# Projection stage of a decoder layer: head sums streamed into one open PSUM bank, and turns interleaved by chunk with a later sequence's products

**Trace summary.** How to read it: one execution, slowest core, us unless ns; L and a number is a source line. 1 busy time by engine, 2 the same in 40 slices (tenths; PEclk the granted TensorE clock), 3 DMA queues, 4 the chain that set the end, 5 groups by cost and what they waited for, 6 DMA issues and landing times. The chain is left out here.

```text
span 2082.9 us, 30434 instructions
## 1 busy us (share of the span) xinstructions
PE 1669.1 (80%) x9645; PEld 1283.6 (62%) x9646; DVE 1459.3 (70%) x4412; ACT 785.2 (38%) x1561; POOL 434.0 (21%) x334
## 2 busy tenths in 40 slices
PE   5988732899999568887265899999989654999996
PEld 3665632899999534544224466655666454899996
DVE  6667588888888458885677789988894324456665
ACT  4345395344444344443022433453333320333331
POOL 1222201445454000000001222213232000122221
PEclk8767755789988677766677899999999855999998
DMA  7623344213222221100220000000000050766662
GB/s 182 172 77 91 112 178 159 45 43 62 59 45 48 76 64 41 31 30 12 60 67 0 2 2 11 12 12 0 11 11 11 10 176 24 230 199 192 194 193 61
DMA packets 188407, 156.44 MB, mean 75 GB/s; under 512 B 109873, under 2 KB 165364, under 8 KB 186906
## 3 DMA queue, kind: packets, MB, share of 16 engines
q1 hardware_dynamic: 180762, 133.27, 22.2%
q0 software_dynamic: 7552, 22.03, 3.3%
HBM read 123.28 MB, written 41.42 MB: 79 GB/s over the span
## 5 line engine op out<-in xcount | busy, mean ns | idle before, releaser
L2273 ACT ACTIVATE expert_hT<-expert_h_bank,expert_b1s 128x128 f32<-128x128 f32 x320 | 91.3, 369 | 191.2 <-PE expert_h_bank L2245 191.2
L2245 PE MATMUL expert_h_bank<-expert_xT,expert_w1s 128*128 128x128 f32 x1280 | 152.2, 278 | 0.0
L2245 PEld LDWEIGHTS expert_h_bank<-expert_xT,expert_w1s 128*128 128x128 f32 x1280 | 148.4, 194 | 0.5
L2257 PE MATMUL expert_o_bank<-cross_w_all,expert_hT 128*128 x640 | 144.6, 379 | 0.0
L1803 POOL TENSOR_TENSOR dec_fo<-dec_fo,keep_x_all 128x1024 f32<-128x1024 f32 x8 | 21.6, 2699 | 552.3 <-ACT dec_fo L1699 552.3
L2257 PEld LDWEIGHTS expert_o_bank<-cross_w_all,expert_hT 128*128 128x128 f32 x640 | 118.6, 190 | 14.5
L1570 PE MATMUL dec_r_bank<-dec_xfT,dec_w 128*128 128x512 f32 x256 | 113.9, 603 | 6.6 <-ACT dec_xfT L1712 6.6
L1593 PE MATMUL dec_o_bank<-dec_w,dec_hid 128*128 128x256 f32 x512 | 111.9, 379 | 0.8 <-ACT dec_hid L1718 0.8
L348 DVE SCALAR_TENSOR_TENSOR qkv_conv<-qkv_pre,qkv_taps,qkv_conv 128x512 f32<-128x512 f32 x144 | 96.1, 740 | 15.3 <-ACT qkv_conv L307 15.3
L1593 PEld LDWEIGHTS dec_o_bank<-dec_w,dec_hid 128*128 128x128 f32 x512 | 97.2, 190 | 14.8 <-ACT dec_hid L1718 1.6
L250 PE MATMUL qkv_mm_bank<-qkv_xt,qkv_w 128*128 128x512 f32 x192 | 94.5, 651 | 12.1 <-DMA qkv_xt<-in_x_T 11.5
(11 more groups left out here) (444 smaller groups left out, 4140.7 us busy)
## 6 DMA issues: line engine op xcount, KB each, us to landing
expert_w1s<-in_L_ffn_W SPq DMA_DIRECT2D x40, 1024.0 KB, 5.7
toeplitz<-in_fir_pad SPq DMA_DIRECT2D x8, 1024.0 KB, 13.5
qk_T<-qkv_act POOLq DMA_DIRECT2D x32, 256.0 KB, 5.5
long_toep<-toeplitz SPq DMA_DIRECT2D x8, 1024.0 KB, 4.6
delta_kq<-qk_T SPq DMA_DIRECT2D x32, 256.0 KB, 3.3
cross_w_all<-in_L_ffn_W SPq DMA_DIRECT2D x8, 1024.0 KB, 10.7
expert_b2s<-in_L_ffn_b SPq DMA_DIRECT2D x40, 128.0 KB, 3.4
qkv_xt<-in_x_T SPq DMA_DIRECT2D x8, 512.0 KB, 4.7
```

The lines of the kernel that those rows point to most:

```text
L2245: mm = nc.tensor.matmul(hb[par][i][:, m * P:(m + 1) * P], w1s[:, slot, k, f:f + P], xT[:, par, k], start=(k == 0), stop=(k == KD - 1))
L2257: mm = nc.tensor.matmul(ob[par][:, 0:D], hT[:, par, k], w2f[:, bass.ds(e * (HT * D) + k * D, D)], start=(k == 0), stop=(k == HT - 1))
L2273: ins = nc.scalar.activation(hT[:, par, f], hb[par][i][:, m * P:(m + 1) * P], ACT.Gelu, bias=b1s[:, slot, f:f + 1])
```

**Starting point.**

| what | value |
|---|---|
| time, median of 3 runs | 2077.36 us (2070.48 to 2092.58) |
| the profiled execution: its own time, its span | 2084.57 us, 2082.9 us |
| mean granted TensorE clock | 0.818 of full speed |
| busy over the whole span | PE 1669.1 us (80%), DVE 1459.3 (70%), ACT 785.2 (38%), POOL 434.0 (21%) |
| first product of the projection stage | at 11.55 us |
| stores of the blocks of sequences 0 to 7 issued at | 63.20, 94.03, 125.12, 155.96, 186.84, 214.55, 242.34, 259.97 us |
| first transfer of the next stage issued | at 263.90 us |
| 32 matmuls of square sums of one sequence | 6.99 us |
| copy of one sequence's blocks | 2 instructions of 384 and 378 ns |
| TensorE and granted clock, 40 to 60 us | 10.23 us busy, clock 0.53 |
| TensorE and granted clock, 80 to 100 us | 18.67 us busy, clock 0.60 |
| TensorE and granted clock, 180 to 200 us | 20.00 us busy, clock 0.80 |

**Reference program.**

```python
def _L0_attn_ref(hidden_states, Wq, Wk, Wv, Wb, conv_q_w, conv_k_w, conv_v_w, fir_short_w, fir_long_w, mlp_w1, mlp_b1, mlp_w2, mlp_b2, gate_log_temp, o_norm_w, Wo):
    ...
    def l2norm(x):
        return x * jax.lax.rsqrt(jnp.sum(x * x, -1, keepdims=True) + 1e-06)
    ...
    q = jax.nn.silu(causal_dwconv(x @ Wq, conv_q_w)).reshape(b, l, NH, DK)
    k = jax.nn.silu(causal_dwconv(x @ Wk, conv_k_w)).reshape(b, l, NH, DK)
    v = jax.nn.silu(causal_dwconv(x @ Wv, conv_v_w)).reshape(b, l, NH, DV)
    beta = jax.nn.sigmoid(x @ Wb)
    delta_out, _S = delta_rule_chunkwise(jnp.transpose(q, (0, 2, 1, 3)), jnp.transpose(k, (0, 2, 1, 3)), jnp.transpose(v, (0, 2, 1, 3)), jnp.transpose(beta, (0, 2, 1)))
    delta_out = jnp.transpose(delta_out, (0, 2, 1, 3))
    vf = v.reshape(b, l, NH * DV)
    fir_short = causal_dwconv(vf, fir_short_w.reshape(NH * DV, FIR_S)).reshape(b, l, NH, DV)
    fir_long = causal_dwconv(vf, fir_long_w.reshape(NH * DV, FIR_L)).reshape(b, l, NH, DV)
    ...
x = _layernorm(x + _L0_attn_ref(x, ...), axis=-1)
x = _layernorm(x + _L0_xattn_ref(x, ctx_768, ...), axis=-1)
x = _layernorm(x + _L0_ffn_ref(x, ...), axis=-1)
```

**Modification.** The sums of squares and the gate's products are no longer made per chunk of tokens. For each sequence they are matmuls over all 512 tokens, with 96 columns of weights (3 kinds x 8 sequences x 4 heads) of which all but a few are zero; they all add into one PSUM bank that stays open over all sequences, so that each sequence adds to its own rows. After the last sequence ScalarE copies the bank, TensorE turns it with 4 transposes, and VectorE writes `raw`. The squares move from GpSimd to ScalarE. The order of the work changes on all engines: TensorE turns one chunk of sequence t-2 ahead of each of the first four products of sequence t, makes the square sums after the fifth, then the sixth product, the gates and the blocks; ScalarE and VectorE follow in the same order, and the short filter of t-1 comes after the convolution of t. The short output is turned in two banks instead of one. The sync queue's program is the same, but for where the zeroed rows are filled. What is left out of the diff is moved or re-indented only.

```diff
+    NR = 3 * B * NH
...
-        wb = sc.sb("wb", [P, KD, NH])
+        wb = sc.sb("wb", [P, KD, 2 * NR])
-        headsel = sc.sb("headsel", [P, 2])
+        headsel = sc.sb("headsel", [P, 2 * NR])
+        stat = keep["fl_all"][:].rearrange("p t e -> p (t e)")[0:NR, 0:S]
...
         act = sc.sb("act", [P, 2, 6, FIRS - 1 + S])
-        sq = sc.sb("sq", [P, 4, S])
+        room = keep["do_all"][:].rearrange("p t e -> p (t e)")
+        sq = room[:, 0:8 * S].rearrange("p (a j s) -> p a j s", a=2, j=4)
...
-        small = [sc.ps(f"small{i}") for i in range(2)]
         kvb = [sc.ps(f"kv{i}") for i in range(2)]
-        fsb = sc.ps("fs")
-        own = [fsb[:, 0:256], kvb[1][:, 0:256]]
+        fsb = [sc.ps(f"fs{i}") for i in range(2)]
+        own = [fsb[1][:, 0:256], kvb[1][:, 0:256]]
 
...
-                sp.dma_start(wb[:], d["L0_attn_Wb"].rearrange("(k p) n -> p k n", p=P)).then_inc(w_in, 16)
+                sp.wait_ge(rows_set, 2)
+                sp.dma_start(wb[:, :, NR - NH:NR], d["L0_attn_Wb"].rearrange("(k p) n -> p k n", p=P)).then_inc(w_in, 16)
...
-                sp.dma_start(headsel[:], d["c_headsel"]).then_inc(w_in, 16)
+                sp.dma_start(headsel[:, NR - 2:NR], d["c_headsel"]).then_inc(w_in, 16)
...
-                    at_least(pe, raw_ev, u - 1)
-                    for c in range(NC):
-                        for k in range(KD):
-                            mm = nc.tensor.matmul(small[par][:, c * NH:(c + 1) * NH], xt[:, par, k, c * P:(c + 1) * P],
-                                                  wb[:, k], start=(k == 0), stop=(k == KD - 1))
...
+
+                def gates(u, par, n):
+                    for k in range(KD):
+                        mm = nc.tensor.matmul(statb[0:NR], wb[:, k, NR - NH - u * NH:2 * NR - NH - u * NH], xt[:, par, k],
+                                              start=(u == 0 and k == 0), stop=False)
                     mm.then_inc(beta_done, 1)
 
-                def turns(u, par, n):
-                    pe.wait_ge(silu_done, u * 6 + 6)
-                    pe.wait_ge(fs_done, u * 2 + 2)
-                    at_least(pe, own_ev, u)
-                    for c in range(NC):
-                        at_least(pe, v_ev, u * 4 + (c - 1))
-                        for j in range(4):
-                            mm = nc.tensor.transpose(kvb[c % 2][:, j * P:(j + 1) * P],
...
-                        mm.then_inc(kv_done, 1)
-                        at_least(pe, fs_ev, u * 4 + c)
-                        for j in range(KD):
-                            o = (c % 2) * D + j * P
-                            mm = nc.tensor.transpose(fsb[:, o:o + P], fsf[:, par, j, c * P:(c + 1) * P], ident[:])
-                        mm.then_inc(fst_done, 1)
+                def turn(u, par, n, c):
+                    at_least(pe, v_ev, u * 4 + (c - 1))
+                    for j in range(4):
+                        mm = nc.tensor.transpose(kvb[c % 2][:, j * P:(j + 1) * P],
...
+                    mm.then_inc(kv_done, 1)
+                    at_least(pe, fs_ev, u * 4 + (c - 1))
+                    for j in range(KD):
+                        mm = nc.tensor.transpose(fsb[c % 2][:, j * P:(j + 1) * P], fsf[:, par, j, c * P:(c + 1) * P], ident[:])
+                    mm.then_inc(fst_done, 1)
+
+                def squares(u, par, n):
+                    pe.wait_ge(sq_done, u + 1)
+                    for j in range(4):
+                        at = NR - 2 - (1 + j // 2) * B * NH - (j % 2) * 2
+                        mm = nc.tensor.matmul(statb[0:NR], headsel[:, at - u * NH:at - u * NH + NR], sq[:, par, j],
+                                              start=False, stop=(u == B - 1 and j == 3))
+                    mm.then_inc(ss_done, 1)
+
+                def blocks(u, par, n):
                     pe.wait_ge(fs_ev, u * 4 + 4)
                     pe.wait_ge(v_ev, u * 4 + 4)
-                    pe.wait_ge(sq_done, u + 1)
-                    for c in range(NC):
-                        for j in range(4):
-                            o = 16 + (j // 2) * 16 + c * NH + (j % 2) * 2
-                            mm = nc.tensor.matmul(small[par][:, o:o + 2], sq[:, j, c * P:(c + 1) * P], headsel[:],
-                                                  start=True, stop=True)
-                    mm.then_inc(ss_done, 1)
                     for c in range(NC):
...
-                pipeline(pe, B, [(2, turns), (0, products)])
+                for t in range(B + 2):
+                    old, new = (t - 2, t % 2, (t - 2) // 2), (t, t % 2, t // 2)
+                    if t >= 2:
+                        pe.wait_ge(silu_done, (t - 2) * 6 + 6)
+                        pe.wait_ge(fs_done, (t - 2) * 2 + 2)
+                        at_least(pe, own_ev, t - 2)
+                    if t < B:
+                        pe.wait_ge(x_in[t % 2], (t // 2) * 16 + 16)
+                    for m in range(6):
+                        if t >= 2 and m < NC:
+                            turn(*old, m)
+                        if t < B:
+                            product(*new, m)
+                        if t >= 2 and m == NC:
+                            squares(*old)
+                    if t < B:
+                        gates(*new)
+                    if t >= 2:
+                        blocks(*old)
+                pe.wait_ge(stat_ev, 1)
+                for c in range(NC):
+                    mm = nc.tensor.transpose(bank[0][:, c * NR:(c + 1) * NR], stat[:, c * P:(c + 1) * P], ident[0:NR, 0:NR])
+                mm.then_inc(stat_turned, 1)
...
+                def square(u, par):
+                    act_e.wait_ge(silu_done, u * 6 + 4)
+                    nc.scalar.activation(sq[:, par], act[:, par, 0:4, FIRS - 1:], ACT.Square).then_inc(sq_done, 1)
+
...
-                pipeline(act_e, B, [(1, silu), (2, copy_turned), (0, copy_out)])
+                for t in range(B + 2):
+                    if t >= 2:
+                        at_least(act_e, k_out[t % 2], (t - 2) // 2 * 16)
+                    if 1 <= t <= B:
+                        at_least(act_e, own_done, t - 2)
+                        at_least(act_e, qk_out[(t - 1) % 2], (t - 1) // 2 * 64)
+                        silu(t - 1, (t - 1) % 2, 0)
+                    for m in range(6):
+                        if 1 <= t <= B and m:
+                            silu(t - 1, (t - 1) % 2, m)
+                        if t >= 2 and m < NC:
+                            copy_turned(t - 2, t % 2, m)
+                        if t < B:
+                            copy_out(t, m)
+                    if 1 <= t <= B:
+                        square(t - 1, (t - 1) % 2)
+                    if t >= 2:
+                        copy_blocks(t - 2, t % 2)
+                act_e.wait_ge(ss_done, B)
+                nc.scalar.activation(stat, statb[0:NR], ACT.Copy).then_inc(stat_ev, 1)
...
-                def copy_turned(u, par, n):
-                    at_least(dve, fs_out[par], n * 16)
-                    for c in range(NC):
-                        dve.wait_ge(fst_done, u * 4 + (c + 1))
-                        nc.vector.tensor_copy(fst[:, par, c],
-                                              fsb[:, (c % 2) * D:(c % 2 + 1) * D]).then_inc(fs_ev, 1)
-                    dve.wait_ge(ss_done, u + 1)
-                    dve.wait_ge(beta_done, u + 1)
-                    for j in range(3):
-                        ins = nc.vector.tensor_copy(raw[:, j, :, bass.ds(u * NH, NH)],
-                                                    small[par][:, j * 16:(j + 1) * 16].rearrange("p (c h) -> p c h", h=NH))
-                    ins.then_inc(raw_ev, 1)
-
-                pipeline(dve, B, [(2, copy_turned), (1, short), (0, convolve)])
+                def copy_turned(u, par, c):
+                    dve.wait_ge(fst_done, u * 4 + (c + 1))
+                    nc.vector.tensor_copy(fst[:, par, c], fsb[c % 2][:, 0:D]).then_inc(fs_ev, 1)
+
+                for t in range(B + 2):
+                    if t >= 2:
+                        at_least(dve, fs_out[t % 2], (t - 2) // 2 * 16)
+                    for m in range(0, 6, 2):
+                        if t >= 2 and m < NC:
+                            copy_turned(t - 2, t % 2, m)
+                            copy_turned(t - 2, t % 2, m + 1)
+                        if t < B:
+                            convolve(t, m)
+                    if 1 <= t <= B:
+                        short(t - 1, (t - 1) % 2, 0)
+                dve.wait_ge(stat_turned, 1)
+                nc.vector.tensor_copy(raw[:].rearrange("p j c e -> p c j e"),
+                                      bank[0][:, 0:NC * NR].rearrange("p (c j e) -> p c j e", c=NC, j=3)).then_inc(raw_ev, 1)
+                dve.wait_ge(raw_ev, 1)
...
-                def squares(u, par, n):
+                nc.gpsimd.memset(wb[:], 0.0).then_inc(rows_set, 1)
+                nc.gpsimd.memset(headsel[:], 0.0).then_inc(rows_set, 1)
+
+                def stores(u, par, n):
```

(89 more changed lines are left out.)

**Outcome.** Faster: a run takes 1.2% less time than it did.

The changed kernel took 2050.6 us (median; 2046.12 to 2064.52) against 2077.36 us before: ratio 0.9875, 95% interval 0.9846 to 0.9904, so 26.8 us less, with 20 to 32 us inside the interval. The forecast was 2067 us, with 2047 to 2084 as its range.

A forecast was written before the change was run, and what follows sets the result against it. The prediction took a loop, not a full engine, to bound the projection stage, with TensorE waiting for x each turn. 7 us lost, 14.4 won and some 3 from shorter turns gave about 10 us won: 2067 us, range 2047 to 2084.

The forecast's parts named there:

- VectorE's wait of 7.24 us for the sums: Projection stage: VectorE's wait for the 32 narrow square sums, 7.24 us, was to be taken off VectorE.
- the short filter's first two operations: VectorE in the projection stage: 4.03 us beside GpSimd's squares, to fall near 1 us with the squares off GpSimd.
- The new sums: TensorE in the projection stage: the sums become 4 full-width products, taking about 3.9 us.
- The load of x: Sync queue: issued only after the blocks are stored, 2.3 us from first store, landing 4.7 us; TensorE waits for it.
- A round: Projection stage: turn and blocks 21 us, low clock 2, copy 0.8, issue 2.3, landing 4.7; 31 us, no less than before.
- some 3 us won by slightly shorter rounds: Projection stage: a term of the sum, some 3 us won from slightly shorter turns.
- The first sequence's blocks: Projection stage: their store comes about 7 us later, since the short filter stands behind a whole convolution.
- The last two rounds: End of projection stage: no products and no x to wait for; about 31 us instead of 45.4, 14.4 us won.
- The gain was to come at the end: Projection stage: the gain was placed in the last two turns, 14.4 us won there.
- A change within 1%: Whole kernel: chance 0.52, against 0.36 for faster by over 1% and 0.12 for slower by over 1%.
- over 20 us were expected if the load of x lands early and VectorE's loop binds: Projection stage: x landing early enough and VectorE's own loop of 26 to 28 us binding would gain over 20 us.
- The strongest way to the other side: Projection stage: idle stretches hold the clock at half, each of six turns takes 3 us more, ending at 2086 us.

**Why the prediction was right in direction and short in size.**

The kernel gained 26.8 us where 10 were forecast, 2050.6 us against 2067 us, which lies inside the stated range. The main cause of the measured outcome is the form of the head sums, together with that of the gates, which was changed with it and not tried apart. With narrow sums and gates put back into the changed kernel, its ratio to the kernel before went from 0.9875 to 0.9938 (2067.92 us): half of the gain was gone, about 13 us. With all else of the change but the old order of the work, the same step took the ratio from 0.9803 (2035.39 us) to 0.9972 (2069.67 us, interval 0.9938 to 1.0005), about 35 us, which leaves a gain that cannot be told from none. In none of these four kernels does VectorE copy sums within a round, so its wait for them is not what the streamed form took away here.

What the form gives is clock rather than work: at 2.4 GHz the narrow sums of a sequence took 3.63 us and the streamed ones 3.60 us. In the kernel before, TensorE's clock fell to 1.2 GHz in an idle stretch of 3.62 us and stayed there through the transposes, the sums (6.99 us, in the first five sequences of eight) and the blocks, until the next products. The mean granted clock from 12 to 220 us rose from 0.75 to 0.87, and was 0.79 with narrow sums and gates put back.

The old order loses more by the narrow form than the new one. In it the sums stand behind an idle stretch and transposes at 0.50 and ran at 0.50 themselves in five sequences of eight, while in the new order they stand behind products at full clock, took 3.63 us in all six rounds that have products too, and the clock fell behind them in four of the six.

The Trainium skill, page "TensorE: Matmul & The Clock Gate", section "What's actually happening", says that idleness throttles the array to 1.2 GHz and activity releases it to 2.4 GHz. The trace agrees on the two levels and on the fall in the idle stretch. It does not agree that work as such brings the clock back: TensorE was busy for 6.94 of 7.00 us of the narrow sums, and the clock stood at 0.50 throughout; with the narrow sums put back in the new order it even fell from 1.00 to 0.56 right behind them in four of six rounds. Here the measurement decides.

Point by point:

- VectorE's wait of 7.24 us for the sums was to go, and with the squares off GpSimd the short filter's first two operations were to fall from 4.03 to about 1 us. Both came true, and they took 0.88 us. But other waits took the place of the 7.24 us: over the five rounds VectorE idled 9.6 us a round before and 12.0 us after. Moving the squares was worth little by itself: the squares alone moved to ScalarE in the kernel before gave 2072.42 us (ratio 0.9969, interval 0.9936 to 1.0002), since VectorE then waited 1.86 and 0.96 us for the products instead. The Trainium skill, page "GPSIMD Engine Reference", section "1. Specifications", lists GpSimd's SBUF interfaces as shared with VectorE, with contention for VectorE instructions in a two-port performance mode or with two SBUF inputs. The trace fits that: the two operations took 4.03 us when they began 0.48 us after GpSimd's square of 3.60 us, and 0.88 us without it.
- The new sums were to take about 3.9 us: right, 3.60 us. What the forecast had no term for is what they do to the clock, and this is the main cause above.
- The load of x, behind the stores of the blocks in the sync queue, was to bind the round: right, but for 2 us only. TensorE waited 38.1 us for it in five rounds. With the load issued a round ahead the kernel took 2041.56 us, the round fell from 29.24 to 27.26 us, where the short filter releases the next turn, and the next stage started at 233.3 in place of 242.8 us.
- A round was to take about 31 us, no less than the 31.09 us of the round that was read: over by 1.8 us. It took 29.24 us, and the rounds of the kernel before were 30.27 us on average over five. The sum also counted some 3 us won by slightly shorter rounds, which 31 us a round does not give and no row was named for; 5.2 us were measured. From the start of a turn at 133.47 us to the copy of the blocks at 155.55 us were 22.1 us, where 23 were forecast; the load landed about 3.9 us after its issue (159.23 to 163.15 us) where 4.7 were taken.
- The first sequence's blocks were to be stored 7 us later: it was 4.9 us.
- The last two rounds, without new products, were to fall from 45.4 to 31 us: this is the term that was mis-sized most. They took 23.8 us, 7.3 less than forecast. In the last one TensorE idled 1.02 us ahead of its restart at 229.67 us, in place of 5.92 us, and took 8.4 us from there to the store, in place of 12.5 us; its transposes and sums ran at the full clock, where the transposes before ran at half.
- The sum was 10 us; the stage gave 21.1 us: 7.3 from the last rounds, 2.2 from the five rounds, 2.1 from the start, less 0.8 behind the last store. The first three of these misses point the same way. The remaining 5.7 us of the median lie inside the interval; the delta-rule stage, the same code, took 336 to 358 us over eight profiled executions.
- The gain was to come at the end. This holds by the blocks' stores, and misleads: by the end of the products the third sequence was already reached 9.9 us earlier. The stores moved to the end of the round, so that work went from the last term into the first two.
- A change within 1% was held the likeliest (0.52, against 0.36 for faster by more), and over 20 us were expected if the load of x lands early and VectorE's loop binds. The kernel gained 26.8 us (1.25%) while TensorE waited for x in each of the five rounds, so the condition that was named is not the one that brought it.

The strongest way to the other side, idle stretches that hold the clock at half, happened in part: the first product behind each wait for x took 3.62 us in place of 1.88. It cost under 2 us a round, and the sums gave 3.4 us back in each of the first five sequences (3.60 us in place of 6.99).

What the forecast did not see is that beside streamed sums the new order is a loss. With everything else of the change and the old order the kernel took 2035.39 us, ratio 0.9803 in place of 0.9875, and the next stage started at 223.8 in place of 242.8 us. With narrow sums the order made no difference that the times can show (ratio 0.9938 in the new order, 0.9972 in the old, intervals overlapping), so the two parts of the change cannot simply be added. Part of the loss is the late load of x (9.5 us of the 19 come back with the load ahead). The rest is, as read, that VectorE's first convolution of a round has to wait for two turned chunks and the two products behind them, and its last one for the sums as well (2.8 us a round), while the short filter behind it releases the next turn; that part was read from the timelines and not tried by itself.

**What to carry to other kernels.**

Read the granted clock of the stretch before costing a group of small matmuls: the same 32 matmuls took 3.65 us in one round and 6.83 us in the next of one kernel, and here the saving of the wider form was that the clock stays up, since at full clock both forms took the same time. When work is interleaved across a loop, follow every queue that is keyed to the moved step: a store that moved to the end of a round took the next load with it, and issuing that load a round ahead brought the next stage forward by 9.5 us. Time the parts of a change one by one: here the new form of the sums brought the gain, and beside it the new order of the work cost 15 us.

**What the runs showed of the hardware.**

The granted clock fell right behind matmuls of two columns that had kept TensorE's row fully busy: in the run with narrow sums in the new order it was 1.00 over 120.4 to 124.0 us and 0.56 over the 3.0 us behind, with no idle time between. It did so in four rounds of six there. With narrow sums in the old order the blocks behind sums at 0.99 ran at 0.50. Behind the streamed sums of the changed kernel it stayed at 1.00 in every round.
